# Edge phases of a graph network: eight buffers for gathered rows, and gathers four turns further ahead

## The diff under test

In phases 0, 1 and 3 the indices, edge attributes, gathered rows and their semaphores get eight buffers instead of four (`RG`), and sync engine and GpSimd call every stage but the load and the gather four turns later in their own orders (`GO`), so the gather of tile m + 4 stands where that of tile m stood. The loop of these phases takes eight turns a pass, after 24 unrolled turns instead of 12. `four` gives the stages whose buffers stay at four their old buffer numbers. Phase 2 is as it was.

```diff
+RG = 8
+GO = 4
-def edge_pipeline(eng, stages):
-    pipeline(eng, NB, 3 * R, stages)
+def edge_pipeline(eng, stages, ring=R):
+    pipeline(eng, NB, 3 * ring, stages, ring)
+
+def four(f):
+
+    def g(i, r, k, parts):
+        f(i, r % R, RG // R * k + r // R, parts)
+    return g
...
-        gidx = [sb(f"gidx{r}", [P, T], U32) for r in range(R)]
+        gidx = [sb(f"gidx{r}", [P, T], U32) for r in range(RG)]
-        xg = [sb(f"xg{r}", [P, T, XW]) for r in range(R)]
+        xg = [sb(f"xg{r}", [P, T, XW]) for r in range(RG)]
...
-                sp.wait_ge(y_ok, due(5 * (i - 3)))
+                sp.wait_ge(y_ok, due(5 * (i - RG + 1)))
...
-                edge_pipeline(sp, ((0, load), (3, load_late), (7, keep_cidx), (7, clear_next)))
+                edge_pipeline(sp, ((0, load), (GO + 3, four(load_late)), (GO + 7, four(keep_cidx)), (GO + 7, clear_next)), RG)
...
-                pool.wait_ge(rows_v, due(4 * (i - 3)))
+                pool.wait_ge(rows_v, due(4 * (i - RG + 1)))
-                pool.wait_ge(rows_a, due(i - 3))
+                pool.wait_ge(rows_a, due(i - RG + 1))
...
-            edge_pipeline(pool, ((0, gather), (6, add)))
+            edge_pipeline(pool, ((0, gather), (GO + 6, four(add))), RG)
...
+    ring, go = (RG, GO) if l == 3 else (R, 0)
+    by_four = four if l == 3 else lambda f: f
...
-                pool.wait_ge(turned, due(NG * (i - 3)))
+                pool.wait_ge(turned, due(NG * (i - ring + 1)))
...
-                edge_pipeline(pool, ((0, gather), (7, add)))
+                edge_pipeline(pool, ((0, gather), (go + 7, by_four(add))), ring)
```

More of the change, by code:

```diff
@@ L199, in edge_phase_01 @@
         esT = [sb(f"esT{r}", [8, B]) for r in range(R)]
-        ea = [sb(f"ea{r}", [P, T, 4]) for r in range(R)]
-        xg = [sb(f"xg{r}", [P, T, XW]) for r in range(R)]
+        ea = [sb(f"ea{r}", [P, T, 4]) for r in range(RG)]
+        xg = [sb(f"xg{r}", [P, T, XW]) for r in range(RG)]
         ya = sb("ya", [P, T, 4])
-        yb = [sb(f"yb{r}", [P, T, 8]) for r in range(R)]
+        yb = [sb(f"yb{r}", [P, T, 8]) for r in range(RG)]
         prod = sb("prod", [P, T, V3])
@@ L229, in edge_phase_01 @@
         pc = ps("pc", [P, T, 256])
-        loaded = [sem(f"loaded{r}") for r in range(R)]
+        loaded = [sem(f"loaded{r}") for r in range(RG)]
         late = [sem(f"late{r}") for r in range(R)]
-        gathered = [sem(f"gathered{r}") for r in range(R)]
+        gathered = [sem(f"gathered{r}") for r in range(RG)]
         y_ok = sem("y_ok")
@@ L310, in _ @@
             else:
-                edge_pipeline(sp, ((0, load), (3, load_late), (5, load_cidx), (7, clear_next)))
+                edge_pipeline(sp, ((0, load), (GO + 3, four(load_late)), (GO + 5, four(load_cidx)), (GO + 7, clear_next)), RG)
             sp.dma_start(later.rearrange("(p r) c -> p (r c)", p=P)[:, NB * ZS * AW[l + 1]:NBH * ZS * AW[l + 1]], zero[:]).then_inc(cleared, 16)
@@ L434, in messages @@
                 v.tensor_tensor(o[:, :, 96:192], o[:, :, 96:192], outer[:], ALU.add).then_inc(msg_v, 1)
-            edge_pipeline(v, ((5, messages), (3, weigh(0)), (4, targets), (3, weigh(1)), (1, make_rows)))
+            edge_pipeline(v, ((5, messages), (3, weigh(0)), (4, four(targets)), (3, weigh(1)), (1, make_rows)), RG)
         @block.scalar
@@ L479, in _ @@
             edge_pipeline(a, ((1, copy_scalars), (3, weights(0)), (4, outputs(0)), (3, weights(1)), (4, outputs(1)), (2, hidden(0)), (5, sums))
-                          + (((2, hidden(1)),) if l == 1 else ()) + ((2, copies),))
+                          + (((2, hidden(1)),) if l == 1 else ()) + ((2, copies),), RG)
         @block.tensor
@@ L540, in sums @@
                 last.then_inc(c_ps, 1)
-            edge_pipeline(pe, ((3, weights(0)), (3, transformed(0)), (4, outputs(0)), (3, weights(1)), (3, transformed(1)), (4, outputs(1)), (2, hidden(0)), (5, sums))
-                          + (((2, hidden(1)),) if l == 1 else ()) + ((2, turn_rows),))
+            edge_pipeline(pe, ((3, weights(0)), (3, transformed(0)), (4, outputs(0)), (3, weights(1)), (3, transformed(1)), (4, outputs(1)), (2, four(hidden(0))), (5, sums))
+                          + (((2, hidden(1)),) if l == 1 else ()) + ((2, turn_rows),), RG)
 def node_phase_01(nc, l, x, agg, xo, wt, width):
@@ L1036, in edge_phase_23 @@
         sem = semaphores(nc, ctx, lambda n: f"{n}_{l}")
-        gidx = [[sb(f"gidx{s}{r}", [P, T], U32) for r in range(R)] for s in range(NS)]
+        gidx = [[sb(f"gidx{s}{r}", [P, T], U32) for r in range(ring)] for s in range(NS)]
         esT = [sb(f"esT{r}", [P, B]) for r in range(R)]
-        xg = [[sb(f"xg{s}{r}", [P, T, 192]) for r in range(R)] for s in range(NS)]
+        xg = [[sb(f"xg{s}{r}", [P, T, 192]) for r in range(ring)] for s in range(NS)]
         y3 = sb("y3", [P, NY, 3])
@@ L1078, in edge_phase_23 @@
         blank = sem("blank")
-        loaded = [sem(f"loaded{r}") for r in range(R)]
+        loaded = [sem(f"loaded{r}") for r in range(ring)]
         late = [sem(f"late{r}") for r in range(R)]
-        gathered = [sem(f"gathered{r}") for r in range(R)]
+        gathered = [sem(f"gathered{r}") for r in range(ring)]
         rows_v = sem("rows_v")
@@ L1145, in _ @@
             if l == 3:
-                edge_pipeline(sp, ((0, load), (4, load_late)))
+                edge_pipeline(sp, ((0, load), (go + 4, by_four(load_late))), ring)
             else:
@@ L1309, in _ @@
             else:
-                edge_pipeline(v, ((6, messages), (4, weigh(0)), (5, targets), (4, weigh(1)), (2, make_rows(0)), (4, weigh(2))))
+                edge_pipeline(v, ((6, messages), (4, weigh(0)), (5, by_four(targets)), (4, weigh(1)), (2, make_rows(0)), (4, weigh(2))), ring)
         @block.scalar
@@ L1357, in _ @@
             else:
-                edge_pipeline(a, ((4, weights(0)), (5, outputs(0, 1)), (4, weights(1)), (5, outputs(2, 3)), (4, weights(2)), (6, sums), (3, copies)))
+                edge_pipeline(a, ((4, weights(0)), (5, outputs(0, 1)), (4, weights(1)), (5, outputs(2, 3)), (4, weights(2)), (6, sums), (3, copies)), ring)
         @block.tensor
@@ L1432, in sums @@
                 last.then_inc(c_ps, 1)
-            first = ((4, weights(0)), (4, transformed(0)), (5, outputs(0, 1)), (4, weights(1)), (4, transformed(1)))
+            w = [by_four(weights(g)) for g in range(3)]
+            first = ((4, w[0]), (4, transformed(0)), (5, outputs(0, 1)), (4, w[1]), (4, transformed(1)))
             if l == 2:
-                edge_pipeline(pe, first + ((4, weights(2)), (5, outputs(2, 3)), (3, turn_rows)))
+                edge_pipeline(pe, first + ((4, w[2]), (5, outputs(2, 3)), (3, turn_rows)))
             else:
-                edge_pipeline(pe, first + ((5, outputs(2, 3)), (4, weights(2)), (6, sums), (3, turn_rows)))
+                edge_pipeline(pe, first + ((5, outputs(2, 3)), (4, w[2]), (6, sums), (3, turn_rows)), ring)
 def hidden_phase(nc, dram, wt, first, ylen):
```

## What the kernel has to compute

```python
f_s, f_v = _lin(s_in, v_in, W1_s, W1_v, node_attr)
h = silu(edge_scalars @ fcW1 / sqrt(RAD))
wA, wB, wC, wD = split(h @ fcW2 / sqrt(HID))
xs, xv = f_s[edge_src], f_v[edge_src]            # gather
edge_feat = concat(wA*xs*y0, wD*(xv . y1), wB*xs*y1, wC*xv*y0)
agg = segment_sum(edge_feat, edge_dst, n)        # sum per node
...
x = layernorm(x + layer0(x)); the same for layers 1, 2 and 3
```

## Baseline

| | us |
|---|---|
| three timed runs | 6022.17, 6019.22, 6019.58 |
| profiled execution, first to last instruction | 6011.6 |
| TensorE busy | 5215.6 (87%) |
| VectorE busy | 4268.3 (71%) |
| GpSimd busy | 3985.2 (66%) |
| ScalarE busy | 3126.1 (52%) |

### Its profile

One profiled execution on the slowest core, in us unless ns is written; L12 is line 12 of the kernel. 1 busy time (PEld: TensorE's weight loads), 2 busy tenths in 40 slices (PEclk: granted clock), 3 DMA queues, 4 the chain that ended last, 5 costly groups with the idle time before them and its releaser, 6 DMA issues. The chain is left out here.

```text
span 6011.6 us, 127002 instructions
## 1 busy us (share of the span) xinstructions
PE 5215.6 (87%) x29532; PEld 4036.3 (67%) x29580; DVE 4268.3 (71%) x14437; ACT 3126.1 (52%) x6748; POOL 3985.2 (66%) x4641
## 2 busy tenths in 40 slices
PE   8898976667999799699988888859999989999677
PEld 6555656664666599577666665648888867777676
DVE  3577757884454488688876777648888877777688
ACT  5333326663444366444444344337777754444688
POOL 8687876775888688776633555556666658887454
PEclk9799989997999899899997777779999989999899
DMA  8577776664666566454533333223333325454676
GB/s 318 138 123 118 120 107 221 215 198 103 128 132 132 148 229 228 133 163 156 163 134 80 90 91 87 80 78 111 109 109 112 112 88 85 86 87 71 221 255 214
DMA packets 547953, 836.99 MB, mean 139 GB/s; under 512 B 200220, under 2 KB 298612, under 8 KB 544436
## 3 DMA queue, kind: packets, MB, share of 16 engines
q1 hardware_dynamic: 397235, 666.91, 35.3%
q0 software_dynamic: 150528, 167.91, 16.7%
HBM read 464.00 MB, written 369.33 MB: 139 GB/s over the span
## 5 line engine op out<-in xcount | busy, mean ns | idle before, releaser
L1164 POOL DMA_INDIRECT xg<-x,gidx x588 | 608.8, 1035 | 245.1 <-issue 171.1
L340 POOL DMA_INDIRECT agg<-summed,cidx x392 | 633.5, 1616 | 206.9 <-issue 111.5
L423 DVE TENSOR_TENSOR pr<-pf,ws 128x512 f32<-128x512 f32 x196 | 135.4, 691 | 467.0 <-PE pf L510 368.7
L1339 ACT ACTIVATE ob<-po 128x416 f32<-128x416 f32 (+1 forms) x392 | 197.7, 504 | 353.8 <-PE po L1416 182.9
L1175 POOL DMA_INDIRECT agg<-summed,cidx x196 | 316.9, 1617 | 77.6 <-issue 57.3
L1824 POOL DMA_INDIRECT old_a<-agg,cidx_a x196 | 188.2, 960 | 262.0 <-DMA agg<-new_a,cidx_a 109.9
L1830 POOL DMA_INDIRECT agg<-new_a,cidx_a x196 | 194.1, 990 | 239.8 <-DVE new_a L1926 182.6
L539 PEld LDWEIGHTS pc<-ob,same 128*128 128x128 f32 x1960 | 273.8, 191 | 81.3 <-issue 81.3
L645 PE MATMUL pk_n<-wsb,xta_n 128*128 128x160 f32 x784 | 193.9, 330 | 130.7 <-DVE y_n L701 130.7
L1402 PE MATMUL ph<-esT,wsb 128*128 128x512 f32 x588 | 304.0, 599 | 2.6 <-DMA trow<-in_src_r 2.6
L539 PE MATMUL pc<-ob,same 128*128 128x161 f32 x1960 | 297.1, 306 | 5.5 <-ACT summed L477 5.5
(11 more groups left out here) (368 smaller groups left out, 18014.8 us busy)
## 6 DMA issues: line engine op xcount, KB each, us to landing
ar_n<-agg SPq DMA_DIRECT2D x194, 322.0 KB
agg<-zero SPq DMA_DIRECT2D x50, 768.0 KB
ar_n<-agg SPq DMA_DIRECT2D x97, 384.0 KB
agg<-zero SPq DMA_DIRECT2D x50, 704.0 KB
ar_n<-agg SPq DMA_DIRECT2D x97, 352.0 KB
agg<-zero_h SPq DMA_DIRECT2D x25, 1288.0 KB, 5.4
agg<-zero SPq DMA_DIRECT2D x50, 644.0 KB
x<-xn_n SPq DMA_DIRECT2D x97, 324.0 KB, 2.7
```

Source lines behind the costliest of these rows:

```text
L340: pool.indirect_dma_start(agg, bass.IndirectOffsetOnAxis(ap=cidx[r][:, t:t + 1], axis=0), summed[u][:, t, :], None, compute_op=ALU.add).th ...
L1164: pool.indirect_dma_start(xg[s][r][:, t, 0:XR], None, x, bass.IndirectOffsetOnAxis(ap=gidx[s][r][:, t:t + 1], axis=0)).then_inc(gathered[r ...
L1339: a.activation(ob[u][:, t, :], po[:, t % 2, 0:TW], ACT.Copy).then_inc(ob_ok, 1)
```

## A guess before measuring

The prediction took GpSimd to set the pace in the three edge phases. Its terms, -3 us (phase 0), -8 us (phase 1) and +6 us (phase 3), sum to -5 us, giving 6015 us, between 6000 and 6034.

## On the chip

The kernel now needs 0.6% more time.

| | median, us | runs | against before |
|---|---|---|---|
| before | 6020.88 | 6019.22 to 6031.32 | |
| after | 6059.61 | 6055.33 to 6068.24 | 1.006, 95% interval 1.0046 to 1.0074 |

What follows compares the result with a forecast made beforehand.

Steps and rivals of the forecast that it cites:

- The sum: Edge phases 0, 1 and 3: idle time filled before the first add against longer drains, -5 us in all.

## Afterwards

### Why the prediction was wrong

The forecast was 6015 us, no change within 0.2%; the kernel took 6059.61 us, 0.6% more than before.

**The main cause was outside what was summed.** The step that failed was the silent one: that only the three edge phases change. The sum put every other phase at nothing, without a reason. Node phase 0, whose code is the same, went from 469.0 to 516.7 us, 47.7 of the 50.2 us between the two profiled spans. The eight-buffer edge phase has 24 unrolled turns and a loop of eight in place of 12 and four, which moved the start of GpSimd's loop in the next phase from instruction 732 of its program to instruction 964. There GpSimd stood still for some 5.3 us in each repeat of the loop, and VectorE, which waits for GpSimd's factors, stood with it (58.7 us before, 105.4 us after). That it is the place was shown from both sides: 104 idle increments put ahead of that loop in the unchanged kernel made its node phase 515.9 us and the kernel 6072.81 us beside 6026.24; 64 of them did no harm (470.2 us, 6018.06 us); 24 of them in the changed kernel brought its node phase back to 468.6 us and the kernel to 6018.02 us.

What happens at the bad place is read from the queue that brings code (queue 14 in the table of DMA queues), and from the trace's records of GpSimd's jumps and register work, which the profile does not count as busy. From one jump back to the next the loop runs 274 instructions. In the kernel after, the first of them started 3.0 us after the jump (median of nine repeats; 0.26 us in the kernel before), and 2.1 us passed between the fourth and the fifth (0.08 us before). With the 104 increments the same two places cost 3.1 and 2.0 us. Smaller delays, of 0.1 and 0.3 us, lie 128 and 256 instructions behind the second one. So code arrives here in blocks of 128 instructions, and one packet of 8 KB is one block. From both bad starts, 836 (the unchanged kernel with 104 increments) and 964, a boundary lies four instructions into the loop, which then touches four blocks (4 + 128 + 128 + 14). By the same boundaries the good starts 732, 796 (with 64 increments) and 988 (the changed kernel with 24) have their first one 108, 44 and 108 instructions in, and the loop touches three.

At a bad place five packets came in each repeat (160 against 115 in all with the 104 increments, for nine repeats); at a good place none came while the loop ran. In the kernel after, one starts 1 to 2 us behind the jump, one once the loop goes on, and one behind each of the three boundaries. The fifth would thus be the block behind the loop, fetched ahead. The Trainium skill, "Runtime: NRT & Kernel Launch", section "Instruction fetch mechanics", says that most engines hold 32 KiB of code, 512 instructions, as a FIFO that is refilled in blocks of 16 KiB, and that a taken branch to a target that is no longer held has to wait for a fetch. The trace agrees with the wait at the jump (3.0 us). It does not agree with the block size on queue 14, which carried 8 KB packets with stalls 128 instructions apart, so the measurement decides there. An estimate by that page's 32 KiB: four blocks of 8 KB are held, so three and the one fetched ahead fit, while four and the one ahead do not. That the block ahead is the one that drives out the first was not tried.

**Phase 0: sign right, size short.** Forecast -3 us (15.5 us of idle time ahead of the first add filled, 12.8 us given back in four more turns of adds alone at the end, the drain); measured -12.7 us. The first term held: the wait ahead of the first add fell from 15.5 to 0.3 us. The second was too small: GpSimd's idle time in the drain rose by 23.7 us, of which 16 fixed gaps of 0.3 us make 4.8, so 18.9 us. Two terms were missing. Some 11 us of waits between the first add and the drain went away, and GpSimd's gathers and adds became 5.5 us shorter in sum (201.9 + 319.7 to 198.0 + 318.1 us). That ScalarE's 65.4 us of waiting for gathered rows would come back as waiting for adds to land was right: that wait rose from 31.7 to 142.2 us.

**Phase 1: right.** Forecast -8 us, measured -7.3 us. The work is the same, the long wait ahead of the first add fell by 20.6 us (25.6 to 5.0 us) where 20.7 were forecast, and the drain gave 14.4 us of it back where 12.8 were forecast.

**Phase 3: sign right, a third of the size.** Forecast +6 us, measured +19.0 us; with phase 3 alone put back to four buffers it took 663.4 us instead of 680.6, so it is its own. The first add came 63.4 us after the first gather instead of 48.7, 14.7 us later, as forecast: 16 more gathers for 20.7 us, less the 6.9 us of waiting that they fill, are 13.8. The sum had taken the cost of a gather and an add as fixed; they rose from 1034 to 1064 ns and from 1617 to 1638 ns, 10.1 us over the phase. GpSimd has hardly another gap there between the first add and the drain, so nothing hid them. The drain cost 15.5 us where 12.8 were forecast. What made gathers and adds longer in phase 3 and shorter in phase 0 is open: no run isolates it.

Taken together the three edge phases came to -12.7 - 7.3 + 19.0 = -1.0 us from first gather to last add, against -5 forecast. That the two lie so close is luck, as phase 0 was missed by 9.7 us one way and phase 3 by 13 us the other. With the loop at a good place the changed kernel took 6018.02 us, and the unchanged one with 64 increments 6018.06 us. More buffers gave GpSimd little where it was already busy all the time: what phases 0 and 1 gained, phase 3 took back. Eight buffers in phases 0 and 1 alone, with the loop moved to a good place, were not run.

### What to carry to other kernels

A change that adds unrolled code to one phase moves every loop behind it in each engine's program. Look for stalls by "issue" that repeat once in a loop pass, and for more instruction packets in the table of DMA queues, before you blame the change's own work. Idle increments of one engine ahead of the loop are a cheap way to test for it, and to mend it. And where one engine is busy without a gap, moving its work ahead mostly trades its idle time in the fill for idle time in the drain (20.6 us against 14.4 in phase 1).

### What the runs showed of the hardware

- A loop of 274 GpSimd instructions ran without any new code packet from three starts, and with five packets of 8 KB and a stall of about 5.3 us in each repeat from two others; the two bad starts lie 128 instructions apart. The delays stand at the jump back and 4, 132 and 260 instructions behind it, so a block is 128 instructions. By these boundaries 17 of 128 starts would make this loop touch four blocks; that is an estimate, as only five starts were run.
- The cost of one indirect DMA on GpSimd is not fixed: the same gather of 128 rows took 1034 ns on average in phase 3 with four buffers and 1064 ns with eight, a single one from 940 ns upward. In phase 0 it went the other way, from 1030 to 1010 ns.
- TensorE's mean granted clock in node phase 0 was 0.95 at 469.0 us and 0.90 at 516.7 us, where the same matmuls stood among more idle time; its busy time rose from 314.59 to 327.13 us. With the increments the same pairs came: 0.90 at 515.9 us, 0.96 at 468.6 us.
